# Mask rows of the keys placed in three spans of chunks, and the order of all steps written anew

## The chip, the cores and the metric

The kernel runs as one program on the 8 cores of one Trainium2 chip. Each core does the whole sequence of steps for its own share of the query tokens; the cores exchange nothing. The time is device microseconds of the slowest core, from a launch of its own; three runs of the kernel before are given with their median, and one more execution was profiled. TensorE is PE in the rows (its weight loads PEld), VectorE is DVE, ScalarE is ACT, GpSimd is POOL and SyncE is SP.

## The reference

One transformer layer over 4096 tokens of 256 features: causal attention with 16 heads of 16 features, then a token-mixing feed-forward part. Everything is float32.

```
h = layernorm(x)
q, k, v = h @ wq.T, h @ wk.T, h @ wv.T              # 16 heads of 16
scores = q k.T / 4, causal mask with -10000
x = x + softmax(scores) v @ wo.T
h = layernorm(x); hp = h shifted by one token
xr, xk = mu_r*h + (1-mu_r)*hp, mu_k*h + (1-mu_k)*hp
x = x + sigmoid(xr @ W_r.T) * (relu(xk @ W_k.T)**2 @ W_v.T)
```

## The kernel before

**Tiles.** The 4096 keys are cut into 8 chunks of 512 tokens (NT = 8, T = 512). A core owns a run of tokens in each of 8 bands and a small run of the first 128, so that all cores have the same causal work. Its queries are handled in 4 ranges R and 4 groups g of four heads, which gives 16 units (R, g).

**Operands of the score.** `keys` and `queries` are fp16 tensors whose partition rows of one head are: three bands of 16 rows (the high half of the projected keys twice and the low half once), then 9 mask rows that hide the keys which a run may not see, then 2 rows for the softmax maximum. The rows 48 to 58 of `keys` (11 rows, for each of the two partition halves e = 0 and 1) are constants. They are copied from `core_key_rows` in DRAM, one and the same string for each of four head pairs. `KR`, `KX` and `KM` in the code are the bounds of these rows.

**Stages of a chunk.** SP loads a chunk of x (`x_load`, 512 KB) into the space that later holds `values`. DVE takes its statistics (`stats`), POOL the reciprocal root (`rstd`) and the scaling (`scale`), PE transposes it (`xturn`, L1025), PE projects it to keys (`project`, L1041), ACT rounds to the high half (L701), DVE makes the low half (L855), and SP copies both halves into the bands of `keys` (`bands`, L472, six transfers of 128 KB). `value` (L1061) makes one of the 32 blocks of v. The queries go the same way (`xqp_load`, `xturn q`, `project q`, `project_mini`, `bands q`).

**Stages of a unit.** `max` (PE L1079 with mask matmuls L968, DVE reduction L873 or L871) finds the row maximum over one chunk for one half e; 20 such steps a unit on average, 320 in all. `negmax` (DVE L880, POOL L642 to L649), `turn_max` (PE L1092) and `m_load` (SP L562) put minus the maximum into the queries. Then come `half` and `score` (PE L985), the exponential on ACT (L730), `pv` (PE L1150), `ctx_out`, and for each range the output part (`ctx_turn` to `out`).

**Order.** Each engine issues in order. The order is one string of letters, `ORDER`; each letter deals the next step of one of eight streams (l loads, k keys, q queries, v values, m maxima, s scores, p sums, f the rest), and every engine walks this list and does its part of each step. SP therefore issues its transfers in the order of the string too, and a step whose inputs are not ready holds all later transfers. Seven PSUM banks are handed out in the same order.

**Waits on the mask rows.** `wait_bands(eng, which)` makes PE wait, ahead of the first `max` that reads a chunk, for the high bands, the low bands and the mask rows of that chunk. The first `max` of all also waits for the queries' bands (L1079 is its matmul).

Of the kernel before, what the change touches and what calls it, by code (L numbers as in the profile page):

```python
# [29 lines left out]
T = 512  # L30
NT = S // T
# [22 lines left out]
PAIRS = H // 2  # L54
# [3 lines left out]
KR = PARTS * DK  # L58
KX = KR + SLOTS
KM = KX + 2  # L60
# [13 lines left out]


PARTS_OF_KEYS = ["q"] + list(range(NT))
RUN_KEYS = [P + BAND * (r + 1) for r in range(BANDS)] + [P]
RUN_CHUNKS = [-(-k // T) for k in RUN_KEYS]
SLOT_BLOCKS = [-(-(P + BAND * i) // P) for i in range(SLOTS)]
# [12 lines left out]
def runs_of(R):  # L92

    return [2 * R, 2 * R + 1] + ([BANDS] if R == 0 else [])
# [29 lines left out]
def remainders(R):  # L124

    runs = [0, 1, 2] if R == 0 else [0, 1] if R < RANGES - 1 else [0]
    width = max(RUN_KEYS[runs_of(R)[n]] % T or P for n in runs)
    return [(n, 0 if n == 2 else 2 * R + 1 + n, width * n) for n in runs], width


def max_steps(R, g):

    whole = [(n, c) for c in range(NT) for n, r in enumerate(runs_of(R)[0:2]) if T * (c + 1) <= RUN_KEYS[r]]
    return [("max", R, g, n, c, e) for n, c in whole + [(0, "rest")] for e in range(2)]


def make_streams():

    def normal(which):
        return [("stats", which), ("rstd", which), ("scale", which)]  # L140

    def turned(which):
        return [("xturn", which, c) for c in range(NC)] + ([("xturn_mini",)] if which == "q" else [])

    def projected(which):
        steps = [("project", which, oc) for oc in range(2)] + ([("project_mini",)] if which == "q" else [])
        if which in PACED_CHUNKS:
            return steps + [("band", which, n, e) for n in range(PARTS) for e in range(2)]
        return steps + [("bands", which)]

    def rows(*parts):
        return [("rows_load", which) for which in parts]

    loads = [("w_load", "wk"), ("x_load", 0), ("w_load", "wq"), ("xqp_load",), ("x_load", 1), ("w_load", "wv"), ("x_load", 2)]
    loads += rows("q", 0) + [("x_load", 3)] + rows(1)
    for j in range(4, NT):
        loads += [("x_load", j)] + rows(j - 2)
    loads += rows(NT - 2, NT - 1)
    keys = [("wstat", "wk"), ("stats", 0), ("rstd", 0), ("wscale", "wk"), ("first_scale",), ("wturn", "wk")] + normal(1)
    for j in range(NT):  # L160
        keys += turned(j) + (normal(j + 2) if j + 2 < NT else []) + projected(j)
    queries = [("wstat", "wq"), ("beta",)] + normal("q") + [("wscale", "wq"), ("wturn", "wq")] + turned("q") + projected("q")

    values = [("wstat", "wv"), ("wscale", "wv"), ("wturn", "wv")]
    values += [step for j in range(NT) for step in [("ones", j)] + [("value", j, k) for k in range(TB)]]

    maxima, scores, sums = [], [], []
    for R, g in UNITS:
        maxima += max_steps(R, g) + [("negmax", R, g), ("turn_max", R, g), ("m_load", R, g)]
        for b in range(len(BLOCKS[R])):  # L170
            scores += [(kind, R, g, b, h) for h in range(2) for kind in ("half", "score")]
            sums.append(("pv", R, g, b))
            if b == 0 and R == 0:
                scores.append(("score", R, g, -1, 2))
                sums.append(("mini_pv", g))
        sums.append(("ctx_out", R, g))

    tokens = [("late_load",), ("xq_load", TILES[0])]
    for n, t in enumerate(TILES):
        if t == RANGES - 1:  # L180
            tokens += [("ctx_turn", t, 0, 2), ("back", t, 0, 1), ("ctx_turn", t, 2, 3), ("ctx_turn", t, 3, 4), ("back", t, 1, 2)]
        else:
            tokens += [("ctx_turn", t, 0, GROUPS), ("back", t, 0, NC)]
        tokens += [("xq_load", TILES[n + 1])] if n + 1 < len(TILES) else []
        tokens += [(kind, t) for kind in ("attn", "stats2", "norm2")]
        tokens += [("turn2", t, 0)] + ([("turn2", t, 1)] if t != MINI else [])
        tokens += [(kind, t) for kind in ("mix", "up", "gate", "down", "out")]
    return {"l": loads, "k": keys, "q": queries, "v": values, "m": maxima, "s": scores, "p": sums, "f": tokens}


ORDER = (
    "lkkkqlklklqlkqllkkkvkqlvkqkkklkvlllkkkvkqvkqkkqvkkkqqkkkkqvvvvklqqlkqkkvvlkkvklkklkvklmmmvvvvvmmmkkv",
    "mkmmkvmmmmkmmkmmkmmkkvmkkvmkmvmmmmkmmmmmkfkkkkkmmmlmmmmmmmmkkvmmssmmmmvvkmfmvmmsssmmmsssspkpmssmmmmp",
    "mpsssvssvmmmmkssmmppmskslmmppssmmkvsssmkssmppmmssssvmmmmkssspmpmssmmssmppmssmmmvssmmvmpssmpkmmmsspmm",
    "mssssfpmfmfsmsmmpssmmsspmsmsfpmmmmfkssssmmppfmmmssvmfffksspmmmkmmsmsfmmssfmssssmmpmmvmmssmfssmpmmmvs",
    "fmspssmmmmmmpfsspfmmmmssssmmppmssmsmmfsmfmmssmmpsmssfmspsmsmmvfsssmsmmpffpmpmmmfssffmmssmssmmfpsmsss",
    "mmpvfmmsskmsspmsmsfmmvmssssmmpmmmmssmppmssmfmmkvfmmmspsmmssmsmksmssmpmsmsmmpssssmlmpmssmssmmpmmsmmms",
    "pmmssmfvsspmmmspsmmssfsmskmmpmmssmpssmssmkmfmffmsmspsmsmmpssssmmpmssmmsspmmsmspmfmssmmmpmmsssspmmmmf",
    "mmssmsspmmssfssmmsmspssmmsfsmssmpmsmsmmppssmmvssmmmpmmmssmpssfssmmssmpmmmsssspmmmmssmmsspmmssmsspmsm",
    "smssmssmpmmssmsspmfmspsmmmsspmmssmsspmmssmssmpmfmssmmpmmsssspmmmsmsmmpssmmmpssmmssssmmmsspmmmspsmssp",  # L200
    "mmsmsfssmmssmpmmmssmfsspssmmmsspssmsmmmsfpmfffpssssffssssssmpppssssfpsssspsspssfsspsssssspsssspfsspf",
    "fpfpfffffffffff",
)


def make_plan():

    streams = {letter: iter(steps) for letter, steps in make_streams().items()}
    return [next(streams[letter]) for letter in "".join(ORDER)]
# [12 lines left out]
def attention_mix(nc, a):  # L222
# [29 lines left out]
    normed_before = {step: [turn for turn in turns if plan.index(turn) < plan.index(step)][-1] for step in plan if step[0] == "back"}  # L252
    part_of = {which: p for p, which in enumerate(PARTS_OF_KEYS)}

# [18 lines left out]
    with ExitStack() as ctx:  # L273
        def sb(name, shape, dt=F32):
            return ctx.enter_context(nc.sbuf_tensor(name, shape, dt))
# [4 lines left out]
        def sem(name):  # L280
            return ctx.enter_context(nc.semaphore(name))


        keys = sb("keys", [P, PAIRS // 2, NT, 2, T], F16)
        queries = sb("queries", [P, PAIRS // 2, 2, QS], F16)
# [80 lines left out]
        consts_loaded = sem("consts_loaded")  # L366
        mix_loaded = sem("mix_loaded")
        eye_loaded = sem("eye_loaded")
        rows_placed = [sem(f"rows_placed_{p}") for p in range(len(PARTS_OF_KEYS))]
        ones_ready = sem("ones_ready")  # L370
        lowest_ready = sem("lowest_ready")
        raw_loaded = {name: sem(name + "_loaded") for name in raw}
# [19 lines left out]
        lo_mini_ready = sem("lo_mini_ready")  # L392
        high_placed = [sem(f"high_placed{p}") for p in range(len(PARTS_OF_KEYS))]
        low_placed = [sem(f"low_placed{p}") for p in range(len(PARTS_OF_KEYS))]
        v_ready = sem("v_ready")
# [79 lines left out]
        def wait_bands(eng, which):  # L475

            part = part_of[which]
            eng.wait_ge(high_placed[part], 16 * 4)
            eng.wait_ge(low_placed[part], 16 * 2)
            eng.wait_ge(rows_placed[part], 16 * 2)  # L480

        def queries_of(g, x, e, columns):

# [21 lines left out]
        def _(sp):  # L505
            for step in plan:
# [6 lines left out]
                elif kind == "xq_load":  # L513
                    t = step[1]
# [6 lines left out]
                elif kind == "rows_load":  # L521
                    which = step[1]
                    for e in range(2):
                        rows = slice(64 * e + KR, 64 * e + KM)
                        if which == "q":
                            sp.dma_start(queries[rows], a["query_rows"]).then_inc(rows_placed[part_of[which]], 16)
                        else:
                            sp.dma_start(keys[rows, :, which].rearrange("k q o t -> k q (o t)"),
                                         a["key_rows"][:, which].unsqueeze(1).broadcast_to([KM - KR, PAIRS // 2, 2 * T]))\
                                .then_inc(rows_placed[part_of[which]], 16)  # L530
                elif kind == "bands":
                    which = step[1]
                    sp.wait_ge(hi_ready, number["project", which, 1] + 1)
# [8 lines left out]
                elif kind == "band":  # L542
                    _, which, band, e = step
# [11 lines left out]
                elif kind == "m_load":  # L555
                    _, R, g = step
# [8 lines left out]
                elif kind == "out":  # L565
                    t = step[1]
# [380 lines left out]
        def _(pe):  # L947
# [47 lines left out]
            for step in plan:  # L995
# [68 lines left out]
                elif kind == "max":  # L1064
                    _, R, g, n, c, e = step
                    if number[step] == 0:
                        pe.wait_ge(consts_loaded, 16 * 5)
                        wait_bands(pe, "q")
                    for chunk in first_reads.get(step, []):
                        wait_bands(pe, chunk)  # L1070
# [246 lines left out]
```

## Time and profile before

| what | us |
|---|---|
| median of three runs | 325.06 (323.99 to 325.91) |
| the profiled execution, its own time | 324.79 |
| its span, slowest core (core 5) | 323.1 |
| spans of the eight cores | 320.7 to 323.1 |
| what lies outside the span | 1.7 |

The span runs from the first to the last instruction of the slowest core. All rows below are of core 5. A busy PE is one on which a matmul is in flight, since matmuls are pipelined. Times in the rows are microseconds from the span's start.

### The profile page before, as it was taken

What the parts mean: (1) busy time and instruction counts of PE and PEld (TensorE: products, weight loads), DVE (VectorE), ACT (ScalarE), POOL (GpSimd) and SP (SyncE); (2) the same over time, 40 slices, a digit from 0 to 9 for tenths busy, and PEclk for the clock granted to TensorE, in tenths of its full rate; (3) what the DMA queues carried; (4) which work ended last, traced back from release to release, by engine and by line L of the source; (5) the groups of instructions that cost most, each with busy time, mean ns of one, the idle gap of its engine ahead of it and who ended that gap; (6) DMA issues with size and microseconds to landing.
All of it is one profiled execution on the core that took longest, in us unless ns stands there. A gap on an engine that the chain in (4) does not pass through costs nothing.

```text
span 323.1 us, 15259 instructions; the slowest of 8 cores (320.7 to 323.1 us)
## 1 busy us (share of the span) xinstructions
PE 303.8 (94%) x6796; PEld 212.7 (66%) x6796; DVE 244.3 (76%) x538; ACT 217.4 (67%) x317; POOL 63.1 (20%) x195
## 2 busy tenths in 40 slices
PE   8799997889999999999999999899999999999985
PEld 8545664555677676766666767667776676678763
DVE  3965444899868779798988989998998998971032
ACT  1334443333587886786778687888979988899932
POOL 5296312343121211102020101110101102020010
PEclk9759999999999999999999999999999999999999
DMA  6956999975723000000000110000000000000000
GB/s 161 297 136 97 142 146 144 184 133 162 113 53 90 6 4 4 4 18 21 19 4 6 36 35 26 21 18 6 21 4 4 20 4 4 2 4 10 17 2 17
DMA packets 10642, 17.76 MB, mean 55 GB/s; under 512 B 2202, under 2 KB 5226, under 8 KB 10554
## 3 DMA queue, kind: packets, MB, share of 16 engines
q1 hardware_dynamic: 10272, 16.63, 25.6%
q8 instruction: 54, 0.88, 1.2%
q0 software_dynamic: 160, 0.08, 0.2%
q14 instruction: 12, 0.10, 0.1%
q10 hardware_dynamic: 144, 0.07, 0.1%
HBM read 9.02 MB, written 0.53 MB: 30 GB/s over the span
## 4 chain that ended last, share of the span: by engine, by line
PE 59%; DVE 19%; ACT 7%; DMA 6%; issue 6%; SPq 2%; POOL 1%; POOLq 0%; DVEq 0%; ACTq 0%
PE ctx_ps L1150 16%; DVE row_max L873 12%; PE banks L1079 10%; PE banks L985 9%; PE banks L1041 8%; ACT probs L730 6%; PE banks L1061 5%; DMA values<-core_x 4%; PE banks L1198 3%; DVE bn L787 2%; DMA early<-core_wq 2%; PE banks L1217 2%; PE banks L1025 1%; SPq L472 1%; PE banks L1092 1%
## 5 line engine op out<-in xcount | busy, mean ns | idle before, releaser
L873 DVE TENSOR_REDUCE row_max<-banks 128x1 f32<-128x512 f32 x288 | 177.8, 681 | 19.3 <-PE banks L1079 12.7
L730 ACT ACTIVATE probs<-banks,pow_out 128x1008 f32<-128x1008 f32 (+3 forms) x164 | 162.2, 1040 | 26.6 <-PE banks L985 25.6
L1150 PE MATMUL ctx_ps<-probs,values 128*32 128x126 f32 (+1 forms) x2656 | 81.7, 264 | 0.5 <-POOL probs L660 0.4
L1079 PE MATMUL banks<-keys,queries 59*64 59x512 f16 (+3 forms) x704 | 77.9, 356 | 3.3 <-issue 2.1
L985 PE MATMUL banks<-queries,keys 59*64 59x126 f16 (+1 forms) x2656 | 69.5, 215 | 2.8 <-ACT probs L730 1.2
L1150 PEld LDWEIGHTS ctx_ps<-probs,values 128*32 128x32 f32 x2656 | 62.8, 109 | 13.4 <-issue 8.8
L985 PEld LDWEIGHTS banks<-queries,keys 59*64 59x64 f16 x2656 | 51.1, 106 | 21.8 <-issue 6.4
L660 POOL TENSOR_SCALAR_AFFINE_SELECT probs<-probs 62x126 f32<-62x126 f32 x64 | 18.7, 293 | 123.8 <-ACT probs L730 123.6
L1079 PEld LDWEIGHTS banks<-keys,queries 59*64 59x64 f16 x704 | 26.7, 105 | 23.5 <-issue 8.7
L1041 PE MATMUL banks<-shared,wkT 128*128 128x512 f32 x64 | 33.4, 660 | 1.5 <-DVE row_max L873 0.8
L1061 PE MATMUL banks<-wvT,shared 128*128 128x256 f32 x128 | 33.4, 392 | 0.0
L701 ACT CAST halves<-banks 128x512 f16<-128x512 f32 x16 | 9.4, 586 | 28.7 <-PE banks L1041 28.6
L1061 PEld LDWEIGHTS banks<-wvT,shared 128*128 128x128 f32 x128 | 22.5, 189 | 6.8 <-issue 3.5
L695 ACT COPY values<-banks 128x256 f32<-128x256 f32 x32 | 12.0, 374 | 16.4 <-PE banks L1061 12.6
L1041 PEld LDWEIGHTS banks<-shared,wkT 128*128 128x128 f32 x64 | 12.4, 207 | 14.1 <-issue 12.4
L855 DVE TENSOR_TENSOR halves<-banks,halves 128x512 f16<-128x512 f32 x16 | 11.0, 689 | 12.9 <-ACT halves L701 12.9
L642 POOL TENSOR_SCALAR neg_max<-neg_max 128x4 f32<-128x4 f32 (+1 forms) x16 | 3.3, 203 | 59.2 <-DVE neg_max L880 59.2
L612 POOL TENSOR_TENSOR rstd<-var_eps,half_minus 128x4 f32<-128x4 f32 (+1 forms) x10 | 9.7, 969 | 22.6 <-DVE var_eps L847 22.6
L625 POOL TENSOR_SCALAR values<-values,rstd 128x256 f32<-128x256 f32 x28 | 13.1, 484 | 0.5
L787 DVE BATCH_NORM_STATS2 bn<-values 128x6 f32<-128x256 f32 x32 | 11.2, 409 | 2.5 <-DMA values<-core_x 2.5
L968 PE MATMUL banks<-eye_big,tri 62*64 62x62 f16 (+1 forms) x144 | 12.0, 188 | 0.0
L888 DVE RECIPROCAL recip<-banks 126x16 f32<-126x16 f32 (+3 forms) x7 | 1.6, 224 | 12.4 <-PE banks L1166 12.2
(120 smaller groups left out, 233.3 us busy)
## 6 DMA issues: line engine op xcount, KB each, us to landing
keys<-halves SPq DMA_DIRECT2D x48, 128.0 KB, 4.5
values<-core_x SPq DMA_DIRECT2D x8, 512.0 KB, 12.9
keys<-core_key_rows SPq DMA_DIRECT2D x16, 88.0 KB
shared<-core_xqp SPq DMA_DIRECT2D x1, 640.0 KB, 9.7
queries<-ctx_sb SPq DMA_DIRECT2D x4, 144.0 KB, 6.5
queries<-max_turned SPq DMA_DIRECT2D x32, 1.0 KB
shared<-core_xq SPq DMA_DIRECT2D x4, 126.0 KB
out<-shared SPq DMA_DIRECT2D x4, 126.0 KB
```

The source lines that it names most:

```text
L625: last = nc.gpsimd.tensor_scalar(src[0:p], src[0:p], rstd[0:p, i:i + 1], 1.0, ALU.mult, ALU.mult)
L660: nc.gpsimd.affine_select(own, own, [[0, 2], [1, RC]], ALU.is_ge, 0.0, base=-1, channel_multiplier=-1)\
L695: nc.scalar.copy(dst, bank[:, 0:D].rearrange("p (h d) -> p h d", d=DK)).then_inc(v_ready, 1)
L730: nc.scalar.activation(probs[:, s % PSLOTS, :, 0:w], banks[:, low:low + 2, 0:w], ACT.Exp, scale=pow_out[:, 5:6]).then_inc(probs_ready, 1)
L787: last = nc.vector.bn_stats(bn[0:p, i], src)
L873: nc.vector.reduce_max(row_max[:, slot, e, n, c:c + 1], bank, AXX).then_inc(max_done, 1)
L968: return nc.tensor.matmul(dst, left, right, start=False, stop=True, tile_position=tile_position)
L985: last = nc.tensor.matmul(banks[head_rows(half, 64), bank_of[score] + e, at:at + TQ - first], keys_of(g, h, e, P * kb + 64 * half, 64), by ...
L1041: last = nc.tensor.matmul(bank, wT[name][:, c, P * oc:P * (oc + 1)], xqT[:, c, 0:QM] if which == "q" else xT[:, which, c], start=(c == 0), ...
L1061: last = nc.tensor.matmul(bank[:, 0:D], xT[:, j, c, P * k:P * (k + 1)], wT["wv"][:, c], start=(c == 0), stop=(c == NC - 1))
L1079: last = nc.tensor.matmul(bank[head_rows(x, 64), at:at + w], queries_of(g, x, e, slice(RS * r, RS * (r + 1))), keys_of(g, x, e, T * c, w), ...
L1150: last = nc.tensor.matmul(ctx_ps[32 * i:32 * i + 32, first:TQ], values[:, v0:v0 + 32], probs[:, slots[x], e, at:at + TQ - first], start=(k ...
```

## The change

The mask rows are placed by spans of chunks, (0, 2), (2, 5) and (5, 8), with two transfers each (one for each e), where there were two transfers for each chunk. A transfer's packets are runs of 2 or 3 chunks (4 or 6 KB), where they were 2 KB; the bytes are the same. A chunk's wait is now on the semaphore of its span. The streams of loads are written out for it, and `ORDER` is a new string, so the place of nearly every step on every engine is another; the steps themselves, their sizes and their number are the same apart from the row loads.

```
+ROW_SPANS = [(0, 2), (2, 5), (5, NT)]
...
-    loads += rows("q", 0) + [("x_load", 3)] + rows(1)
-    for j in range(4, NT):
-        loads += [("x_load", j)] + rows(j - 2)
-    loads += rows(NT - 2, NT - 1)
+    loads += rows("q", 0) + [("x_load", 3)]
+    loads += [("x_load", 4)] + rows(1) + [("x_load", 5), ("x_load", 6)] + rows(2) + [("x_load", 7)]
...
 ORDER = (
-    "lkkkqlklklqlkqllkkkvkqlvkqkkklkvlllkkkvkqvkqkkqvkkkqqkkkkqvvvvklqqlkqkkvvlkkvklkklkvklmmmvvvvvmmmkkv",
+    "kkqlkkqkqlqklkklklkvqlkkklklvlkkvvlkqkkvqlqkvkqvkvkklvvqkqkqkkvlvvkvkkqqvkkkkkkkvkvkmmvlmvmmvllkkvmk",
...
-        rows_placed = [sem(f"rows_placed_{p}") for p in range(len(PARTS_OF_KEYS))]
+        query_rows_placed = sem("query_rows_placed")
+        key_rows_placed = [sem(f"key_rows_placed_{n}") for n in range(len(ROW_SPANS))]
...
-            eng.wait_ge(rows_placed[part], 16 * 2)
+            rows = query_rows_placed if which == "q" else key_rows_placed[[which < end for _, end in ROW_SPANS].index(True)]
+            eng.wait_ge(rows, 16 * 2)
...
-                            sp.dma_start(keys[rows, :, which].rearrange("k q o t -> k q (o t)"),
-                                         a["key_rows"][:, which].unsqueeze(1).broadcast_to([KM - KR, PAIRS // 2, 2 * T]))\
-                                .then_inc(rows_placed[part_of[which]], 16)
+                            first, end = ROW_SPANS[which]
+                            sp.dma_start(keys[rows, :, first:end].rearrange("k q j o t -> k q (j o t)"),
+                                         a["key_rows"][:, first:end].rearrange("k j t -> k (j t)").unsqueeze(1)
+                                         .broadcast_to([KM - KR, PAIRS // 2, 2 * T * (end - first)])).then_inc(key_rows_placed[which], 16)
```

Dealt out, the two strings give these orders of SP's transfers (x3 is `x_load` of chunk 3, "rows 2-4" the mask rows of the chunks 2 to 4), up to the late loads:

```
before: wk x0 wq xqp x1 wv x2 rows-q rows0 x3 rows1 x4 | bands0 bands1 rows2 x5 | bands-q bands2 rows3 x6 rows4 x7 |
        bands3 m(0,0) bands4 m(0,1) late bands5 m(0,2) rows5 m(0,3) ... rows6 (in range 1) ... rows7 (in range 2)
after:  wk x0 wq xqp x1 wv x2 rows-q rows0-1 x3 | bands0 x4 rows2-4 bands1 x5 | bands-q bands2 x6 rows5-7 x7 |
        bands3 m(0,0) bands4 m(0,1) bands5 m(0,2) m(0,3) ... late ...
```

and these of PE up to the first `max` (T is `xturn`, P `project`, V `value`, W `wturn`, mini the small query part; V1.0 is block 0 of chunk 1):

```
before: beta Wk T0 P0a Wv P0b T1 V0.0 Wq Tqa V0.1 P1 Tqb Tmini T2 Pqa V0.2 V0.3 V1.0 Pqb Pmini
        P2 V1.1 V1.2 T3 V1.3 P3 | max
after:  beta Wk T0 P0a P0b Wv T1 V0.0 Wq Tqa V0.1 Tqb V0.2 V0.3 P1 V1.0 Tmini Pqa T2a Pqb T2b V1.1 V1.2 V1.3 P2a Pmini
        V2.0 P2b T3 V2.1 P3a V2.2 P3b | max
```

On DVE, `beta` (L814 to L818) now comes ahead of `first_scale` (L834), and the statistics of chunk 2 ahead of the scaling of wv.

## Rows read from the trace of the kernel before

**Rows 1.** The profile's page: busy time of the engines; sizes of transfers.

```profile
PE 303.8 (94%) x6796; PEld 212.7 (66%) x6796; DVE 244.3 (76%) x538; ACT 217.4 (67%) x317; POOL 63.1 (20%) x195
...
values<-core_x SPq DMA_DIRECT2D x8, 512.0 KB, 12.9
keys<-core_key_rows SPq DMA_DIRECT2D x16, 88.0 KB
```

**Rows 2.** Busy time by stage: PE, PEld, DVE, ACT, POOL, clock, DMA share, GB/s.

```profile
0.00:52.00 52.00, 45.37 (x200) 30.37 (x200) 27.59 (x105) 18.23 (x36) 24.81 (x53) 0.90 0.83 162
52.00:88.00 36.00, 33.71 (x304) 20.50 (x294) 30.73 (x67) 13.76 (x29) 9.93 (x34) 1.00 0.82 151
88.00:288.00 200.00, 195.44 (x5582) 139.02 (x5583) 178.69 (x344) 162.29 (x215) 25.11 (x98) 1.00 0.07 18
```

**Rows 3.** The chain that ended last: start, length, what.

```profile
31.51 1.02 PE banks L1025 x8
...
34.25 2.59 PE banks L1061 x12
36.84 1.72 PE banks L1041 x4
38.56 0.84 PE banks L1050 x8
...
48.43 12.33 DMA values<-core_x
```

**Rows 4.** Timeline of PE up to the first max.

```profile
18.59 1.09 PE L1005 MATMUL banks<-eye,early 128*128 128x128 f32 x4 [0.65 <-DVE early L829]
...
25.45 0.63 PE L1005 MATMUL banks<-eye,early 128*128 128x128 f32 x4 [0.78 <-issue]
...
51.63 0.42 PE L1079 MATMUL banks<-keys,queries 59*64 59x512 f16 x4 [1.71 <-issue]
```

**Rows 5.** Timeline of SP: start and length of issue, transfers.

```profile
9.97 0.54 SPq L520 DMA_DIRECT2D values<-core_x  x1
23.58 11.57 SPq L472 DMA_DIRECT2D keys<-halves  x12
36.31 0.41 SPq L520 DMA_DIRECT2D values<-core_x  x1
39.79 2.44 SPq L472 DMA_DIRECT2D queries<-ctx_sb  x4
42.32 1.17 SPq L472 DMA_DIRECT2D queries<-early  x2
...
85.64 1.14 SPq L528 DMA_DIRECT2D keys<-core_key_rows  x2
...
191.59 2.13 SPq L528 DMA_DIRECT2D keys<-core_key_rows  x2
```

**Rows 6.** DMA in two stretches, columns as in the rows by stage.

```profile
24.00:32.00 8.00, 7.22 (x35) 4.52 (x34) 4.39 (x15) 3.90 (x10) 5.50 (x11) 1.00 0.67 98
32.00:64.00 32.00, 29.42 (x164) 18.39 (x162) 16.53 (x47) 12.05 (x27) 8.06 (x19) 1.00 1.02 153
```

**Rows 7.** Landing of the queries' bands, issued from 39.7 on.

```profile
DMA to landing us min/median/max: 5.8/7.7/8.5
```

**Rows 8.** Landing of the load of chunk 7, issued at 49.85.

```profile
DMA to landing us min/median/max: 16.2/16.2/16.2
```

**Rows 9.** Timeline of DVE, early and around the first maxima.

```profile
11.29 0.61 DVE L834 TENSOR_SCALAR values<-values,rstd 128x256 f32<-128x256 f32 x2
...
12.19 0.15 DVE L818 TENSOR_SCALAR pow_in<-pow_in 128x1 f32<-128x1 f32 x1
...
56.31 1.88 DVE L873 TENSOR_REDUCE row_max<-banks 128x1 f32<-128x512 f32 x3 [2.32 <-PE banks L968]
...
60.79 1.40 DVE L787 BATCH_NORM_STATS2 bn<-values 128x6 f32<-128x256 f32 x4 [0.82 <-DMA values<-core_x]
...
68.52 1.39 DVE L787 BATCH_NORM_STATS2 bn<-values 128x6 f32<-128x256 f32 x4
```

More of the change, by code:

```diff
@@ L191 @@
 ORDER = (
-    "lkkkqlklklqlkqllkkkvkqlvkqkkklkvlllkkkvkqvkqkkqvkkkqqkkkkqvvvvklqqlkqkkvvlkkvklkklkvklmmmvvvvvmmmkkv",
[L193 to L202, printed above, removed]
+    "kkqlkkqkqlqklkklklkvqlkkklklvlkkvvlkqkkvqlqkvkqvkvkklvvqkqkqkkvlvvkvkkqqvkkkkkkkvkvkmmvlmvmmvllkkvmk",
+    "mmvmvmkkmkmmmmkmmmmkkvmkkvmmkmmkmmmmkmmmkkkkkmmmmmmmmmmmkkvmmssmmvmmsskfmsvvmssmmsspmssmmmpppkssmmvm",
+    "mmsssppmssmmmvmsksmmkfsspmpmsmmssssmppmsmsmssmppmkmsmssvmmsskmmssmppmmssmmppmmssfkmmssvfmmssmmmmpfss",
+    "sskpmmsmmmspvssmmfssmfmpmmmsspfkssmmsspmmmmffmfksspmmmsmsmmvmsmspmmssmmffmssmmpmsmspkfssmmpmkmssmmfv",
+    "mssmmmpssfmmmsmmmsfpmsmsvssmfmssmpmspmsmmfssmfmpssmmmpssfssvmssmfvfsspmmmmpssffmpmmmmssfssmmsmspmkms",
+    "smmpssmmpmsmmmskpssmmfvmssfmmmssmpfssmfmmfpfmmpmmsmmmsvssmssmmssmpmmssmsspmmssmmmpssmmsspmmmsssspmms",
+    "smssfpmkmmssmmmpvsmsssmmkpmssmmssmpmmssmffpfssmmpmssmsmmmssspssmmmsspmpssmssmfmmssmmfmmsspmssmmmssmp",
+    "mmsspmsmsmspmmmssspmsmsmsspmmssfssmpsmsfmmmvssmmpmmssmsspmssmmpmmssssmpmfmmmmssmmpssmsmspmsmsfssmssm",
+    "mssmpmssfmmpmmmspspssmmssmpssmmsmspmssmsmmsmmpmssmsmspmmmsmsmssmpmmsssmspmmssmssmmssmppssmssmmpmmmss",
+    "mfmmsspssmmssmmmsspmmssmsspmmmfsspmfssfffpssssffsssspsssspfpssssspsssmpsfspsssssspsspssfsssspffpppff",
+    "ffffffffff",
 )
@@ L525, in _ @@
                         if which == "q":
-                            sp.dma_start(queries[rows], a["query_rows"]).then_inc(rows_placed[part_of[which]], 16)
+                            sp.dma_start(queries[rows], a["query_rows"]).then_inc(query_rows_placed, 16)
                         else:
-                            sp.dma_start(keys[rows, :, which].rearrange("k q o t -> k q (o t)"),
-                                         a["key_rows"][:, which].unsqueeze(1).broadcast_to([KM - KR, PAIRS // 2, 2 * T]))\
-                                .then_inc(rows_placed[part_of[which]], 16)
+                            first, end = ROW_SPANS[which]
+                            sp.dma_start(keys[rows, :, first:end].rearrange("k q j o t -> k q (j o t)"),
+                                         a["key_rows"][:, first:end].rearrange("k j t -> k (j t)").unsqueeze(1)
+                                         .broadcast_to([KM - KR, PAIRS // 2, 2 * T * (end - first)])).then_inc(key_rows_placed[which], 16)
                 elif kind == "bands":
```

## The prediction

> **What bounds the kernel now.** I read the page first, then busy time by stage, then the chain of waits, then the timelines of SP, PE and DVE up to 90 us, and last the landings of single transfers. The page shows PE in flight for 303.8 of the 323.1 us of span and DVE for 244.3 [rows 1]. The stages say more [rows 2]. From 88 to 288 us PE is in flight for 195.4 of 200 us and DVE for 178.7, and the DMA engines are busy for 0.07: PE sets the pace, DVE is close behind, and no transfer can matter there unless it is late by tens of us. From 52 to 88 us DVE has 30.7 of 36 us and PE 33.7, with the DMA at 0.82: here the first maxima run, and DVE has little to spare. Before 52 us PE idles for 6.6 us [rows 2].
>
> Where the mask rows can matter is the stretch from 24 to 70 us. From 32 to 64 us the DMA engines have a share of 1.02, so they are full, at 153 GB/s; from 24 to 32 us they have 0.67 [rows 6]. Two things wait for them. The first `max` starts at 51.63, with PE idle for 1.71 us ahead of it [rows 4]; the row says "issue", but the last bands of the queries were sent at about 42.9 [rows 5] and the slowest landing of that batch is 8.5 us [rows 7], which gives 51.4. So PE waits for the bands of the queries, not for mask rows. And the load of chunk 6 lands 12.33 us after its issue at 48.43 [rows 3]; DVE waits 0.82 us for it [rows 9]. The load of chunk 7 lands at 49.85 + 16.2 = 66.05 [rows 8] and is used at 68.52 [rows 9], 2.5 us of slack. Everything SP sends goes through full engines in order, so whatever is put ahead of these three delays them.
>
> **Fewer transfers.** Ten issues of SP go away, about 0.5 us each (a pair took 1.14 us at 85.64, 2.13 at 191.59, the first and the last of three late pairs) [rows 5]. No PE wait hangs on SP's issue of row loads there: the transfers behind these pairs are `m_load`s and bands for much later units, and DVE and PE have other work [rows 2]. The bounds are 0 and the 1.1 us of the one pair ahead of x5; I take 0. If the cover were gone, it would be those 1.1 us, once. The bytes stay: 16 transfers of 88 KB [rows 1] are 1408 KB either way.
>
> **Where the bytes go.** What is new is which bytes stand ahead of what. (a) Ahead of the queries' bands: x4 (512 KB) was sent at 9.97, into idle time, and now comes behind bands 0, whose issue begins at 23.58 [rows 5]; the rows of the chunks 3 and 4 join those of chunk 2 while those of chunk 1 went earlier, 352 KB more. Together 864 KB, at 153 GB/s 5.8 us. The idle share of 24 to 32 us, 0.33 of 8 us, swallows 2.6 us [rows 6]. Delay 3.2 us. (b) Ahead of x6: x4 and one chunk of rows more (688 KB), 4.6 less 2.6, delay 2.0: it lands at 62.8. (c) Ahead of x7: x4 and the rows of three chunks more (1040 KB), 7.0 less 2.6, delay 4.4: 70.4.
>
> **The order up to the first max.** On PE the project of the small query part now comes behind one more half of `project` (1.72 us) and three more values (2.59) [rows 3], 4.3 us. `first_scale` behind `beta` starts at 12.34, the end of L818, where it started at 11.29: 1.05 us later [rows 9], and the first transposes with it. Against this the two waits of 0.65 and 0.78 us for the scaled weights wv and wq go [rows 4], since wv's turn now stands behind the second half of `project` 0 and DVE has done both scalings by then. Net: `project_mini` ends at 39.40 + 4.3 - 0.4 = 43.3, and the queries' bands go out 3.9 us later. They land at 51.6 + 3.9 = 55.5 by the issue, at 51.6 + 3.2 = 54.8 by the bytes; I take 55.0. PE has 8.8 us for that time (three values 2.59, three halves of `project` 5.16, the transposes of chunk 3 1.02 [rows 3]) and is through at 52.1, so the wait ahead of the first max grows from 1.7 to about 2.9 us. The first max is 3.4 us later, with three values (2.6 us) more done: PE alone loses 0.8.
>
> **From there to 84 us, where DVE rules.** In the new order only one value and two half transposes stand between the first reductions, so DVE does not sit 2.32 us behind four values as at 56.31 [rows 9]; eight reductions at about 0.6 us and the matmuls between them take some 6 us, and DVE is at the statistics of chunk 6 at 61.0. The load lands at 62.8, so it waits 1.8 us, and starts 2.0 us later than at 60.79. Behind this wait stand the reductions of the second unit, and for them PE (the banks are full). The statistics of chunk 7 come 2.0 us later as well, at 70.5, just when the load lands (70.4): no wait more. PE has one value (0.86) more behind it when the last `project` of this stretch (of chunk 6) ends than before. Loss of the stretch: 2.0 - 0.9 = 1.1 us. This takes the 0.8 in; it isn't added. Bounds: 0, if DVE's slack after 88 us (10%) takes all of it; 3.4, if the shift of the first max stays in full.
>
> **The rest of the string.** What the new order is worth from 88 us on has no row: the operations are the same. The bound on the gain is PE's idle time there, 4.6 of 200 us [rows 2]. A loss has the same size at hand, as nothing in the string makes it smaller. Counted in the strings, runs of four or more `max` steps with no other work of PE between them are 11 before and 6 after, and pairs of scores with nothing between them 22 and 13; both are places where PE stands before banks that DVE or ACT still holds. I take a gain of 0.6 us, an eighth of the idle time. After the last `max` stand 20 scores in place of 19, and 12 `pv` both times, so the tail stays.
>
> **Sum.** 324.79 (the profiled execution's own time, 0.3 under the median of the runs) + 1.1 + 0 - 0.6 = 325.3.
>
> On the six transfers a rule speaks against the change. The Trainium skill, page "DMA: Bandwidth & Descriptors", section "Queues, rings and completion order" with the paragraph "How many engines (k)", says that a transfer from SP is dealt to the largest number up to 16 that divides the slowest dimension of both sides. With 11 partitions that is 11 engines, before as after, so a lump of 528 KB would hold 11 engines for 16/11 as long as an even deal: an estimate of 1.6 us more ahead of x7, which would land at 72.0. No row read here shows single engines.
>
> **Rivals.** (1) Slower: the lump of rows in front of x7. Place: DVE's statistics of chunk 7. It decides if x7 lands after 70.5; every us past it holds DVE and the `max` steps behind. For it: the landings already grow from 12.3 to 16.2 us in before. Against it: the packets of 4 and 6 KB may go faster. If x7 lands at 72 to 73 and the queries' bands at 55.5 or later, the stretch costs 3.4 us in place of 1.1 and the string nothing: 324.8 + 3.4 = 328.2. This is also where the rule of 11 engines would lead. (2) Faster: the DMA keeps up (x4 and the rows of three chunks fit into the idle share of 24 to 32 us), and the first max comes near 52.5, with three values more done, a gain of 2.6 - 0.9 = 1.7, and the smoother order takes a third of the idle time after 88 us, 1.5: 321.6. For it: the smaller count of long runs; against it: the 1.02. (3) Nothing arrives: the transfers are hidden, and order and loss cancel: 324.8. (4) My forecast.
>
> **Numbers.** Less than 0.5%, 1.6 us, can't be told from no change here; the three runs before spread over 1.9 us. Forecast and (3), within 0.5%, have 0.24 and 0.12; (2) has 0.33; (1) has 0.31. The forecast is 325.3. For the range the rivals' ends are needed: (2) with half the idle time saved is 320.8, (1) with both bounds at their worst about 329.5; 321 to 329 leaves some 2 in 10 out. The forecast's own range is 323.5 to 327.
>
> **What would show it.** In the profile after: SP sends x4 at about 27 us and the queries' bands from 43.5 on; the first L1079 near 55 with an idle time ahead of about 3 us; the DVE statistics (L787) of chunk 6 near 63 behind a DMA wait of about 2 us, of chunk 7 near 70.5 with hardly a wait; six issues of L528, none after 60 us; idle PE between 88 and 288 us of 3 to 5 us. I am wrong if the first max comes before 53 or after 57, if DVE is not late at 70 us, or if the stretch from 88 us on changes its length by more than 2 us.

## The result, and the profile after

The changed kernel is slower: 331.75 us median of 4 runs (330.55 to 343.15), beside 325.45 us for the kernel before on the same chip. The ratio is 1.019, with a 95% interval of 1.0145 to 1.0241: slower, by 1.5 to 2.4%. The forecast was 325.3 with a range up to 329, so the time lies outside it. In some executions one half of the chip runs at a lower clock; the ratios here leave those out.

The profiled execution took 332.52 us, its span on the slowest core (core 3) is 330.8. Lines of the code stand two further down than before (L1081 is the `max` matmul, L1043 `project`, L789 `stats`, L875 the reduction). First the page: busy times, and the sizes of transfers.

```profile
PE 305.7 (92%) x6796; PEld 213.9 (65%) x6796; DVE 244.3 (74%) x538; ACT 217.4 (66%) x317; POOL 63.4 (19%) x195
...
values<-core_x SPq DMA_DIRECT2D x8, 512.0 KB, 10.5
keys<-core_key_rows SPq DMA_DIRECT2D x4, 264.0 KB
```

The work is the same as in [rows 1]; the span is longer. (Of the six row loads the first two, of two chunks, are a group of their own.) Busy time by stage, cut at the first `max`, at the end of the `project` of chunk 6 and near the last maxima:

```profile
0.00:56.60 56.60, 47.02 (x202) 33.59 (x202) 27.05 (x104) 18.56 (x38) 24.50 (x52) 0.91 0.75 152
56.60:90.80 34.20, 29.83 (x227) 16.68 (x227) 26.46 (x60) 9.84 (x22) 9.55 (x31) 0.90 0.90 130
90.80:292.00 201.20, 195.62 (x5513) 137.94 (x5515) 180.04 (x342) 162.33 (x217) 25.36 (x101) 1.00 0.08 21
```

[Rows 2] have their second cut at 88 us; the `project` of chunk 6 ends at 82.2 us there. Cut at that end, the kernel before has this second stretch:

```profile
51.60:82.20 30.60, 28.28 (x234) 17.22 (x235) 25.76 (x59) 10.31 (x22) 8.96 (x30) 1.00 0.84 158
```

From 90.8 us on nothing is lost: PE idles 5.6 of 201.2 us, before 4.6 of 200 [rows 2]. The loss is ahead of it, and in the second stretch PE idles 4.4 us where it idled 2.3, at a granted clock of 0.90 where it was 1.00. Over all eight cores, medians of three events read from PE's records:

```
              first max   end of project 6   last max   end of span
before           50.2          80.9            286.3       322.3
after            54.0          87.9            291.1       327.8
difference       +3.8          +7.0            +4.8        +5.5
```

So 3.8 us are lost up to the first `max`, 3.2 more up to the `project` of chunk 6, and about 1.5 comes back later.

**Up to the first max.** The timeline of PE, core 3:

```profile
22.83 1.09 PE L1007 MATMUL banks<-eye,early 128*128 128x128 f32 x4 [4.04 <-DVE early L831]
...
55.14 1.88 PE L1043 MATMUL banks<-shared,wkT 128*128 128x512 f32 x4
56.95 0.42 PE L1081 MATMUL banks<-keys,queries 59*64 59x512 f16 x4
```

and of DVE ahead of that wait:

```profile
19.80 1.41 DVE L789 BATCH_NORM_STATS2 bn<-values 128x6 f32<-128x256 f32 x4 [1.36 <-DMA values<-core_x]
...
21.76 0.92 DVE L831 TENSOR_SCALAR early<-early,wv_mean_var 128x256 f32<-128x256 f32 x2
```

PE waits 4.04 us for the scaled wv, where [rows 4] have 0.65. The scaling stands behind the statistics of chunk 2 on DVE, and these wait for x2, which lands at 19.7. On this core the first `max` then starts with no wait in front of it; on the cores 2 and 7 there is one of 0.8 and 0.9 us. On every core it starts 0.2 to 0.5 us behind the landing of the queries' bands, so PE and these bands are late together (e2 below tells which of them decides). SP's timeline shows the queries' bands sent at 47.09 (39.79 in [rows 5]), x4 at 25.12, the rows 5 to 7 at 55.80 and x7 at 56.79:

```profile
25.12 0.59 SPq L521 DMA_DIRECT2D values<-core_x  x1
25.75 0.94 SPq L530 DMA_DIRECT2D keys<-core_key_rows  x2
...
47.09 2.43 SPq L472 DMA_DIRECT2D queries<-ctx_sb  x4
...
55.80 0.95 SPq L530 DMA_DIRECT2D keys<-core_key_rows  x2
56.79 0.40 SPq L521 DMA_DIRECT2D values<-core_x  x1
```

**Behind the first max.** DVE around the two late loads:

```profile
64.12 1.40 DVE L789 BATCH_NORM_STATS2 bn<-values 128x6 f32<-128x256 f32 x4
...
74.39 1.41 DVE L789 BATCH_NORM_STATS2 bn<-values 128x6 f32<-128x256 f32 x4 [2.09 <-DMA values<-core_x]
```

Chunk 6 is there in time (on three other cores DVE waits 0.5 to 0.8 us for it). DVE is free for chunk 7 at 72.30 and waits 2.09 us; on the eight cores this wait is 2.0 to 3.5 us. PE waits for the reductions queued behind that statistics step (its timeline):

```profile
77.06 0.53 PE L1081 MATMUL banks<-keys,queries 59*64 59x128 f16 x6 [2.31 <-DVE row_max L875]
```

and then its clock is halved, as the stretches of 4 us show (PE busy 1.72 of 4.00, then a granted clock of 0.54 and 0.60, that is, mostly the 1.2 GHz level):

```profile
72.00:76.00 4.00, 1.72 (x33) 0.83 (x31) 1.88 (x9) 1.08 (x3) 0.88 (x5) 1.00 0.99 139
76.00:80.00 4.00, 2.80 (x11) 1.57 (x12) 3.97 (x12) 0.00 (x0) 2.88 (x5) 0.54 0.92 132
80.00:84.00 4.00, 4.00 (x7) 1.49 (x6) 1.79 (x4) 0.59 (x1) 0.88 (x5) 0.60 0.44 75
```

The chain that ended last runs through it. The same eight matmuls of a `project` take 6.37 us at the low clock and 3.67 in the next one:

```profile
56.79 17.57 DMA values<-core_x
74.39 1.42 DVE bn L789 x4
76.41 1.20 DVE row_max L875 x2
77.75 6.37 PE banks L1043 x8
...
87.08 3.67 PE banks L1043 x8
```

All eight cores have such a stretch, of 3.4 to 6.8 us, beginning between 73 and 76 us. In the kernel before no core has one between 55 us and the tail.

Landings, medians over the cores, read from the increments of the transfers' semaphores (us):

```
                     x4   bands 0  rows 2-4  x5   bands q  x6   rows 5-7    x7
before              23.6   31.0       -     43.4   50.0   59.3  (singly)   64.9
after               32.2   29.3     38.6    45.2   53.8   61.5    68.6     72.1
six early (e8)      27.7   34.8     31.0    40.3   48.3   55.2    90.7     59.0
x4 early (e11)      28.1   33.1     30.8    41.2   51.9   59.1    68.5     62.4
```

On core 3 the two transfers of the rows 5 to 7 land in eleven pieces each (66.8 to 68.0 and 70.2 to 71.1), and x7 lands on five of the sixteen DMA engines at 67.6 to 67.8 and on eleven at 73.4 to 74.4: on eleven it stood behind the rows. The Trainium skill, page "DMA: Bandwidth & Descriptors", section "Why a DMA increments its semaphore by 16 and not by 1", paragraph "How many engines (k)", says that a transfer is dealt to the largest number up to 16 that divides the slowest dimension of both sides, which is 11 for these 11 partitions; the trace agrees, with eleven landings. The prediction's estimate from this rule, x7 at 72.0, came out at 72.1, but in part by chance: x6 landed 1.3 us ahead of the forecast, and the rows took 7.1 us behind it, where 16/11 of 3.5 us is 5.1.

### The profile page after: what moved, and what is told of

Same layout as the page of the kernel before. It is cut to its first block, busy times and chain, and to the rows that moved or that the text cites. A ratio compares the mean times of both kernels' runs of the same rounds, so it can differ in the third digit from the quotient of the medians.

```text
span 330.8 us, 15240 instructions; the slowest of 8 cores (324.7 to 330.8 us)
## 1 busy us (share of the span) xinstructions
PE 305.7 (92%) x6796; PEld 213.9 (65%) x6796; DVE 244.3 (74%) x538; ACT 217.4 (66%) x317; POOL 63.4 (19%) x195
## 4 chain that ended last, share of the span: by engine, by line
PE 52%; DVE 18%; DMA 10%; ACT 9%; issue 6%; SPq 3%; POOL 1%; POOLq 0%; ACTq 0%; DVEq 0%
PE ctx_ps L1152 14%; DVE row_max L875 12%; PE banks L1081 10%; DMA values<-core_x 10%; PE banks L987 8%; ACT probs L732 6%; PE banks L1063 5%; PE banks L1043 5%; PE banks L1200 2%; DVE bn L789 1%; PE banks L1027 1%; PE banks L1219 1%; SPq L472 1%; SPq L511 1%; PE banks L1094 1%
## 5 line engine op out<-in xcount | busy, mean ns | idle before, releaser
L875 DVE TENSOR_REDUCE row_max<-banks 128x1 f32<-128x512 f32 x288 | 177.6, 680 | 17.0 <-PE banks L1081 14.3
L1152 PE MATMUL ctx_ps<-probs,values 128*32 128x126 f32 (+1 forms) x2656 | 83.4, 264 | 0.5 <-issue 0.2
L1081 PE MATMUL banks<-keys,queries 59*64 59x512 f16 (+3 forms) x704 | 76.4, 356 | 4.0 <-DVE row_max L875 2.5
L987 PE MATMUL banks<-queries,keys 59*64 59x126 f16 (+1 forms) x2656 | 71.3, 215 | 2.2 <-ACT probs L732 1.3
L987 PEld LDWEIGHTS banks<-queries,keys 59*64 59x64 f16 x2656 | 52.3, 106 | 22.4 <-ACT probs L732 6.9
L1081 PEld LDWEIGHTS banks<-keys,queries 59*64 59x64 f16 x704 | 26.0, 105 | 24.8 <-DVE row_max L875 8.6
L1063 PE MATMUL banks<-wvT,shared 128*128 128x256 f32 x128 | 35.1, 402 | 0.3 <-ACT values L697 0.2
L1043 PE MATMUL banks<-shared,wkT 128*128 128x512 f32 x64 | 32.9, 651 | 2.7 <-ACT shared L686 2.1
L697 ACT COPY values<-banks 128x256 f32<-128x256 f32 x32 | 11.9, 382 | 19.7 <-POOL values L602 12.8
L1043 PEld LDWEIGHTS banks<-shared,wkT 128*128 128x128 f32 x64 | 12.5, 206 | 15.8 <-issue 11.6
L789 DVE BATCH_NORM_STATS2 bn<-values 128x6 f32<-128x256 f32 x32 | 11.2, 411 | 5.9 <-DMA values<-core_x 5.9
```

Source lines behind the costliest of these rows:

```text
L697: nc.scalar.copy(dst, bank[:, 0:D].rearrange("p (h d) -> p h d", d=DK)).then_inc(v_ready, 1)
L789: last = nc.vector.bn_stats(bn[0:p, i], src)
L875: nc.vector.reduce_max(row_max[:, slot, e, n, c:c + 1], bank, AXX).then_inc(max_done, 1)
L987: last = nc.tensor.matmul(banks[head_rows(half, 64), bank_of[score] + e, at:at + TQ - first], keys_of(g, h, e, P * kb + 64 * half, 64), by ...
L1043: last = nc.tensor.matmul(bank, wT[name][:, c, P * oc:P * (oc + 1)], xqT[:, c, 0:QM] if which == "q" else xT[:, which, c], start=(c == 0), ...
L1063: last = nc.tensor.matmul(bank[:, 0:D], xT[:, j, c, P * k:P * (k + 1)], wT["wv"][:, c], start=(c == 0), stop=(c == NC - 1))
```

## The experiments

Two theories for the loss. Mine after reading the trace: the place of two things in the order, the scaling of wv (4 us of idle PE) and the rows 5 to 7 ahead of x7 (a wait, and the low clock behind it). Rivals: the size of the transfers; ACT, whose copies of the values 1.0 and 2.0 wait for POOL; or the rest of the string.

**The wait for wv alone (e1_wv).** One letter of the string moves, so that the scaling of wv stands ahead of the statistics of chunk 2.

```
-"kkqlkkqkqlqklkklklkvqlkkklklvlkkvv...
+"kkqlkkqkqlqklkklklkvqlkvkklkllkkvv...
```

> The changed kernel with one step of the order moved: the scaling of wv on DVE stands ahead of the statistics of chunk 2 again, as in before. My theory: the 4.0 us that PE waits for the scaled wv at 22.8 us fall under 1 us, and the first max comes 2.5 to 3 us earlier (about 51 at the median of the cores). If that moves the end, the ratio to before falls from 1.019 to about 1.010. Rival: the landing of x7 (74.4 us) sets the end of this stage anyway; then DVE's wait for x7 grows from 2.1 to about 4 to 5 us, and the ratio stays at 1.017 to 1.019.

Ratio 1.0099 (1.0068 to 1.0129). PE goes into wv's turn without a wait (its timeline, core 4); the queries' bands land at 51.6 at the median in place of 53.8, and the first `max` comes at 52.1. The wait for x7 stays, and on seven of the eight cores the low clock behind it, from 71.5 to 73.2 us on (second fence, DVE's timeline):

```profile
20.25 0.60 PE L1007 MATMUL banks<-eye,early 128*128 128x128 f32 x4
```

```profile
71.33 1.41 DVE L789 BATCH_NORM_STATS2 bn<-values 128x6 f32<-128x256 f32 x4 [2.72 <-DMA values<-core_x]
```

About half of the loss hangs on the place of this one step.

**The values that wait for POOL (e2_ones).** The values 1.0 and 2.0 go behind the transposes that POOL's ones wait for.

```
-...kkvvlkqkkvqlqkvkqvkvkklvvqkqkqkkvlvvkvkkqqvkkkkkkk...
+...kkvvlkqkkvqlqkvkqvkvkklvqkqkqkvkvlvvkvkkqqkkkkvkkk...
```

> The changed kernel with two steps moved: the value of block 0 of chunk 1 behind the transposes of chunk 2, and that of chunk 2 behind the transposes of chunk 3, since ACT's copy of these values waits for POOL's ones, which wait for these transposes. My theory: ACT's waits for POOL of 5.4 and 3.6 us go, PE's waits of 2.1 us for ACT's copies go, the queries' bands go out about 1 us earlier and the bands of chunk 2 about 1.5 us earlier, x7 with them; ratio about 1.013. Rival: ACT has slack there; then its waits go and the ratio stays at 1.017 to 1.019.

Ratio 1.0182 (1.0124 to 1.0239), first `max` at 54.1: nothing moves. ACT's waits for POOL do shrink (in sum from 8.9 to 14.1 us on a core to 0 to 5.0), and PE now gets to the first `max` early, but waits there for the queries' bands, which land at 53.9 as in the changed kernel. The wait is 1.3 to 6.0 us on the eight cores (timeline of PE, core 5):

```profile
52.90 0.42 PE L1081 MATMUL banks<-keys,queries 59*64 59x512 f16 x4 [1.32 <-issue]
```

So it is the landing of these bands that sets the first `max`, and ACT's waits cost nothing in front of it.

**The rows behind x7 (e3_x7).**

```
-... ("x_load", 6)] + rows(2) + [("x_load", 7)]
+... ("x_load", 6), ("x_load", 7)] + rows(2)
```

> The changed kernel with the rows of the chunks 5 to 7 sent behind x7 instead of ahead of it, nothing else. My theory: x7 lands near 70 us instead of 74.4, DVE's wait of 2.1 us for it goes, with it PE's wait of 2.3 us, and the half clock that follows it (3.4 to 6.8 us on every core from 73 to 76 us on) is gone or shorter; ratio 1.003 to 1.010. Rival: the half clock comes from something else (the stage's f32 projections, or what ran before), then it stays, and the ratio falls by no more than 0.006, to about 1.013. If the lump doesn't matter, x7 lands as before and the ratio stays at 1.019.

Ratio 1.0056 (1.0037 to 1.0075). On core 6 DVE goes into the statistics of chunk 7 without a wait, and both late `project` run at full clock. On the cores 0, 1 and 7 too DVE has no such wait and no low clock follows; on these four x7 lands at 62.3 to 67.2, earlier than the 70 expected. Timelines of core 6, DVE and then PE:

```profile
69.23 1.39 DVE L789 BATCH_NORM_STATS2 bn<-values 128x6 f32<-128x256 f32 x4
```

```profile
72.59 3.67 PE L1043 MATMUL banks<-shared,wkT 128*128 128x512 f32 x8 [0.32 <-DVE row_max L875]
...
79.26 3.67 PE L1043 MATMUL banks<-shared,wkT 128*128 128x512 f32 x8 [0.32 <-DVE row_max L875]
```

The place of one line in the list of loads is 1.4%, the largest single part.

**Six transfers in the order of before (e4_sixonly).** The spans stand where rows 0, rows 2 and rows 5 stood; the string is that of before.

> The six transfers alone: the order string of before, in which five of the row loads are taken out, the spans (0, 2), (2, 5) and (5, 8) standing where the rows of the chunks 0, 2 and 5 stood. If the loss lies in the new order of the steps (my theory), this runs as before: ratio to before 0.997 to 1.003, first L1081 at 50 to 52 us, no wait of DVE for x7. If the larger transfers themselves cost (rival: a lump of 264 KB holds the DMA), it is slower by 1% or more and the loads of x behind them land 3 us or more later. If issuing fewer transfers is worth something by itself, it is faster by 0.3% or more.

Ratio 1.0379 (1.0343 to 1.0415): my expectation failed, and by far; the time is the rival's. Rows 2 to 4, now all ahead of x5 and of the queries' bands, land 7.0 us after bands 1, and the queries' bands at 55.6 in place of 50.0. PE waits 7.16 us for its first `max` and then has the low clock (timeline of PE, then the stretches):

```profile
57.89 0.65 PE L1080 MATMUL banks<-keys,queries 59*64 59x512 f16 x4 [7.16 <-issue]
```

```profile
52.00:56.00 4.00, 0.00 (x0) 0.00 (x0) 2.52 (x10) 0.00 (x0) 2.46 (x5) 0.98 1.04 135
56.00:60.00 4.00, 2.11 (x13) 1.31 (x14) 1.39 (x3) 0.00 (x0) 0.55 (x2) 0.50 1.11 144
```

So six transfers at these places cost twice the loss without any new order. What made the rows dear, their size or their place, this run doesn't tell; e5 and e8 do: six transfers in the old order at other places (e8) cost nothing that can be told.

**Sixteen transfers in the new order (e5_sixteen).** Each span is sent chunk by chunk at the same place.

```
+for j in range(*ROW_SPANS[which]):
+    sp.dma_start(keys[rows, :, j]..., a["key_rows"][:, j]...)
```

> The changed kernel's order with the rows sent chunk by chunk again, sixteen transfers of 88 KB at the places of the six. If the bytes and their place cost (my theory), x7 lands as in the changed kernel or a little earlier (71 to 72 us at the median of the cores) and the ratio to before is 1.012 to 1.020. If the packets of 6 KB or the size of a transfer cost (rival), the rows of three chunks take 5.7 us in place of 7.1, x7 lands 1.4 us earlier or more, DVE's wait for it goes, and the ratio falls under 1.010. If fewer issues were worth something, it is slower than 1.019.

There are too few runs for a ratio; its two lowest are 332.14 and 333.11 (the changed kernel has 330.55 and 330.99). The landings are those of the changed kernel (rows 5 to 7 at 69.0, x7 at 72.4), and so are the wait and the slow `project` behind it (DVE, then PE):

```profile
75.11 1.41 DVE L789 BATCH_NORM_STATS2 bn<-values 128x6 f32<-128x256 f32 x4 [3.42 <-DMA values<-core_x]
```

```profile
78.47 5.26 PE L1043 MATMUL banks<-shared,wkT 128*128 128x512 f32 x8
...
86.70 3.67 PE L1043 MATMUL banks<-shared,wkT 128*128 128x512 f32 x8 [0.32 <-DVE row_max L875]
```

At these places neither the number nor the size of the transfers counts, as far as the landings and these two times tell, but what stands behind them.

**Both mended (e6_wv_x7), and with the values too (e7_all).** The edits of e1 and e3 together; then those of e2 as well.

> Two moves together: the scaling of wv ahead of the statistics of chunk 2 and the rows of the chunks 5 to 7 behind x7. If the two losses are separate and add up (1.019 less 0.009 less 0.013), the ratio to before is 0.994 to 1.000, with the first max at 52 us at the median of the cores, x7 at 65 to 68 us, and no half clock between 60 and 90 us. Rival: they cover the same time, then the ratio is 1.004 to 1.008.

> The same two moves and the two values behind the transposes that POOL's ones wait for. If ACT's waits for POOL had only been hidden by the later waits, this is 0.3% or more faster than the run with two moves; if ACT has slack there, it is the same within 0.2%.

Ratios 1.0069 (1.0037 to 1.0101) and 1.0080 (1.0038 to 1.0121). By the ratio the two cures do not add up: with the rows behind x7, moving wv brings no more. Yet the median core of the profile of e6 ends at 320.7, ahead of before (322.3). The slowest core counts, and some cores lag (the list of spans, then PE's first `max` on core 3):

```profile
core 0: 319.2 us, clock 0.999
...
core 3: 324.7 us, clock 0.984
```

```profile
55.11 0.42 PE L1081 MATMUL banks<-keys,queries 59*64 59x512 f16 x4 [3.23 <-issue]
```

The cores 3, 7 and 1 are the last, with 324.7, 324.6 and 322.1, and they are the ones on which PE waits for the queries' bands, 2.1 to 3.2 us: the bands land there at 54.2 to 55.4, on the other five at 50.8 to 52.0. In e7 it is the same with the cores 1, 2 and 6 (bands at 54.2 to 55.4, waits of 4.4 to 5.3 us, ends of 324.6 to 325.9 beside 318.1 to 320.6). What still stands ahead of these bands is x4 and the rows 2 to 4; e11 moves them. The lagging cores have the low clock for 6.8 us from 11 to 13 us on, but so has core 5 of e6, which doesn't lag; what makes it these cores is open.

**Rows early (e8_early).** The string of before with six transfers: rows 0-1 ahead of x3, rows 2-4 behind x4 and ahead of all bands, rows 5-7 where before has rows 5. (The expectation has the rows 2-4 ahead of x4.)

> The six transfers in the order of before, placed where the DMA idles or nobody waits: rows 0 to 1 ahead of x3, rows 2 to 4 behind x3 and ahead of x4 (before any bands), rows 5 to 7 where the rows of chunk 5 stood. My theory (the place of the rows decides, not their number): the queries' bands land about 2 us earlier than in before, x6 and x7 4 us earlier, the first max comes at 48.5 to 50, and the ratio is 0.990 to 1.000. Rival: the larger transfers cost wherever they stand, since they delay x4 and the first bands; then PE waits there and the ratio is over 1.003.

Ratio 1.0015 (0.998 to 1.0051). The early part gains as meant: median first `max` 49.0, `project` of chunk 6 through at 78.8. It is given back at 91 us. There PE waits 1.69 us ahead of a score matmul, and five cores have the low clock at 91 to 94 us. The `m_load` that SP sends behind the rows 5 to 7 lands at 92.1 on core 0, against 86.3 in e9 (timeline of PE, core 0):

```profile
93.07 0.25 PE L986 MATMUL banks<-queries,keys 59*64 59x63 f16 x7 [1.69 <-issue]
```

**The late rows one by one (e9_late_rows).** As e8, but rows 5, 6 and 7 each by itself where before has them.

```
-ROW_SPANS = [(0, 2), (2, 5), (5, NT)]
+ROW_SPANS = [(0, 2), (2, 5), (5, 6), (6, 7), (7, NT)]
```

> The order of before; rows 0-1 and rows 2-4 in spans (both ahead of bands 0, rows 2-4 behind x4), rows 5, 6 and 7 each by itself where before has them. Theory (what stands ahead of the queries' bands and of the m_loads sets the time, not the count of transfers): first max near 49, project of chunk 6 through near 79 as with rows 5-7 in one span, but no half clock at 91 to 94 us since only one chunk of rows stands ahead of the m_load of the third group; ratio 0.992 to 0.998. Rival (the 2 us gained by 80 us are given back to DVE after 88 us, whatever the rows do): 0.998 to 1.003.

Ratio 0.989 (0.9823 to 0.9959). This version beats both kernels. PE's wait at 91 us is 0.56 in place of 1.69, and no core has the low clock between 55 us and the tail:

```profile
90.88 0.25 PE L985 MATMUL banks<-queries,keys 59*64 59x63 f16 x7 [0.56 <-issue]
```

**The lump alone (e10_lump).** The kernel before, with its rows 5, 6 and 7 ahead of x7.

```
-        loads += [("x_load", j)] + rows(j - 2)
+        loads += (rows(NT - 3, NT - 2, NT - 1) if j == NT - 1 else []) + [("x_load", j)] + ...
```

> The kernel before with one thing changed: its rows of the chunks 5, 6 and 7 go out ahead of x7, by their six transfers, in place of late. Theory (the lump ahead of x7 by itself makes the loss at 70 to 76 us): x7 lands 5.7 to 7.1 us later than 64.9, at 70.6 to 72; DVE waits 1.5 to 3.5 us for it, the granted clock is at half behind that wait on most cores, the project of chunk 6 ends at 84 to 87 in place of 80.9, ratio 1.008 to 1.018. Rival (a wait of this size is given back after 88 us, and the loss in the changed kernel comes from its order): ratio 0.997 to 1.004.

Ratio 1.005 (1.0004 to 1.0096), between the ranges of theory and rival. The premise failed: in the profile x7 lands at 65.4 to 67.8 on the cores 0 to 2, at most 3.2 us later than on the same core before, and not 5.7 to 7.1. (On core 3 it lands at 71.0; that core has the low clock for 13.7 us from 11 us on and comes 3 us later to its first `max` too.) On these four cores DVE waits at most 0.8 us for x7 and the clock stays at full from 60 to 90 us (timeline of DVE, core 0):

```profile
67.57 1.41 DVE L786 BATCH_NORM_STATS2 bn<-values 128x6 f32<-128x256 f32 x4 [0.71 <-DMA values<-core_x]
```

So rows ahead of x7 are not very dear in themselves; they are once x7 comes 2 us or more after DVE is free for it. How much later they make it differs: the 88 packets of x7 on the eleven engines took 465 to 479 ns each (mean of a core) in the changed kernel and 231 to 241 here. The new order is not the reason, as in the kernel before they took 368 to 431. What is stays open.

**The new order, mended (e11_x4_early).** The edits of e6, and x4 and the rows 2 to 4 right behind x3, ahead of bands 0.

> The changed kernel with the scaling of wv ahead of the statistics of chunk 2, x4 and the rows of the chunks 2 to 4 sent right behind x3, ahead of bands 0, and the rows 5-7 behind x7. Theory (the order of PE's steps is as good as that of before once nothing waits): the queries' bands land by 50, the first max starts at 51 to 52.5 where PE itself gets there, no wait of over 1 us for x6 or x7, project of chunk 6 through by 82, ratio 0.988 to 0.998. Rival (the order of the changed kernel has some core at half clock near 12 us in most executions, whatever the transfers do, and the slowest core counts): 1.000 to 1.008.

Ratio 0.997 (0.9947 to 0.999): at the near edge of what can be told from no change. The queries' bands land at 51.9 at the median, later than the 50 expected, but on all cores at 50.8 to 53.0, and on none does PE wait more than 0.3 us for its first `max` (e6: up to 3.2). Six cores have the low clock near 12 us, as the rival says, but they end at 320.4 to 322.6 (before: 322.3 at the median). On no core does the statistics step of chunk 6 or 7 wait for its load (DVE's timeline, core 2):

```profile
60.13 1.39 DVE L789 BATCH_NORM_STATS2 bn<-values 128x6 f32<-128x256 f32 x4
68.24 1.39 DVE L789 BATCH_NORM_STATS2 bn<-values 128x6 f32<-128x256 f32 x4
```

The new string is then as good as the kernel before. Only its transfers stood wrongly, and one scaling. The old string with its rows mended (e9) has 0.989; the two intervals overlap, so which of the strings is better is not settled.

## Why the prediction was wrong

- **"The two waits of 0.65 and 0.78 us for the scaled weights wv and wq go" failed first.** The step counted only what stands ahead of the turn on PE, and took DVE to have done the scaling by then. On DVE the statistics of chunk 2 stand ahead of it now and wait for x2. The diff's own order of DVE, quoted ahead of the prediction, says so; the landing of x2 was not put beside it. PE waits 4.04 us on core 3, and e1 shows the price: 1.9 us at the first `max`.
- **The first max near 55: the size and what decides were right, the way there not.** The median is 54.0, 3.8 later than before (predicted 3.4). The queries' bands decide, as predicted (e2 shows it), and land at 53.8. But PE was to be there 2.9 us ahead of them; held by the wait for wv, it comes so late itself that hardly a wait is left. And the same wait is part of why the bands are late: without it (e1) they land 2.2 us earlier. That the size fits is in part luck.
- **Chunk 6 was sized rightly as a landing** (2.2 us later at the median, predicted 2.0). The wait of 1.8 us for it did not come (0.8 at most), since DVE was later too.
- **"The statistics of chunk 7 come 2.0 us later as well, at 70.5, just when the load lands (70.4): no wait more" failed second, and weighs most.** DVE was free at 72.30 on core 3, x7 landed there at 74.4 (median 72.1). The mis-sized term is the delay of x7, 4.4 us in the sum and 7.2 at the median. The rows of three chunks were priced by their bytes as if spread over all engines, 3.5 us; they landed 7.1 us after x6. e3, which only puts them behind x7, takes back 1.4%.
- **The low clock behind a wait is in no term of the sum.** The wait of 2.09 us was followed by a `project` of 6.37 us in place of 3.67, 2.7 us more. In the kernel before, core 3 alone has such a stretch at a wait of this part (at 51.6), and the rows read were of core 5.
- **Fewer transfers for 0 us held** (e5's landings show it). After 88 us a gain of 0.6 us was guessed and 1.5 came back: the sign fits by luck, as no run shows that the string did it.
- **Rival (1) was right on the place and the point of decision** (x7 after 70.5 at DVE's statistics of chunk 7). Its 328.2 is short by 3.5 us; its other condition, the queries' bands at 55.5 or later, was not met at the median (53.8), and it had neither the wait for wv nor the low clock. On medians the parts measured are +3.8, +3.2 and -1.5.

Open: why in e6, where the cures of e1 and e3 do not add up, the queries' bands are late on some cores and not on others, and why the same packets of x7 took twice as long in the changed kernel as in e10.

## What to carry over

When an order is rewritten, put every in-order engine's list beside the landing of each load: a step that moves up one place behind a step that waits for a load inherits the wait. Put transfers nobody needs soon into the idle time ahead of the full stretch or one by one behind it, and not as a lump ahead of a load that has two us of slack: that cost 1.4% in the changed kernel (e3) and about 0.5% in e10. Price a wait of PE with the work behind it at the low clock, too.

## What was not expected of the hardware

- In the changed kernel PE's wait behind x7 (2.31 us of it in one piece on core 3) was followed on all eight cores by a granted clock of half for 3.4 to 6.8 us; in e4 the wait ahead of the first `max` (7.16 us on core 5) by 6.8 to 10.2 us, and there six of the eight cores show another 3.4 us of it some 50 us later.
- A load of 512 KB sent behind the rows finishes on five engines 5.6 to 6.8 us ahead of the other eleven (core 3: 67.6 to 67.8, then 73.4 to 74.4). Even before, x7 lands so on core 5: five at 59.8 to 60.8, eleven at 64.3 to 66.0.
